# Convolution and spectral layer: other VectorE instructions in the wave stage, and a GpSimd table built in eight pieces

**Trace summary.** The page is one execution under the profiler, slowest core; times in us unless marked ns, Lnnn a source line. Parts: engine busy times, 40 slices in busy tenths (PEclk is TensorE's granted clock), DMA queues, the critical chain, the costliest instruction groups (busy, mean ns, idle before and its releaser), DMA issues. The chain is left out here.

```text
span 7488.6 us, 207232 instructions
## 1 busy us (share of the span) xinstructions
PE 5883.5 (79%) x84432; PEld 5147.5 (69%) x84432; DVE 5563.6 (74%) x12554; ACT 3418.1 (46%) x4761; POOL 1728.9 (23%) x675
## 2 busy tenths in 40 slices
PE   0018888888888888898914878778778599999999
PEld 0017777777777777787814666667667488888888
DVE  8956777777777777777799999999989555555555
ACT  0015444544444444554304767767767233333333
POOL 4712211212211222222103444444444000000000
PEclk9989999999999999999957999999999799999999
DMA  8745555555555555555302434334343466556664
GB/s 355 314 99 98 93 105 102 103 99 98 83 105 102 107 97 105 98 92 98 77 24 103 160 138 160 152 145 160 143 154 140 117 174 174 165 166 175 175 170 141
DMA packets 925195, 1004.85 MB, mean 134 GB/s; under 512 B 65070, under 2 KB 903342, under 8 KB 903470
## 3 DMA queue, kind: packets, MB, share of 16 engines
q1 hardware_dynamic: 924334, 992.40, 50.1%
HBM read 587.44 MB, written 404.82 MB: 133 GB/s over the span
## 5 line engine op out<-in xcount | busy, mean ns | idle before, releaser
L844 PE MATMUL psV<-ws,X 128*128 128x96 f16 x24768 | 1108.2, 209 | 233.5 <-issue 119.6
L844 PEld LDWEIGHTS psV<-ws,X 128*128 128x128 f16 x24768 | 1097.9, 100 | 242.6 <-issue 124.4
L803 POOL TENSOR_TENSOR X<-raw_x,X 128x2048 f16<-128x2048 f32 x192 | 683.6, 3561 | 2512.0 <-ACT raw_x L922 2512.0
L1470 PEld LDWEIGHTS psX<-HL,SB 128*128 128x128 f16 x24384 | 795.3, 100 | 364.9 <-issue 336.3
L1470 PE MATMUL psX<-HL,SB 128*128 128x64 f16 x24384 | 820.9, 196 | 248.8 <-DVE SB L1290 206.9
L934 ACT ACTIVATE halves<-psV 128x480 f32<-128x480 f32 (+2 forms) x544 | 312.6, 575 | 1296.2 <-PE psV L844 839.7
L1404 POOL TENSOR_TENSOR D<-D,stdp 128x1024 f32<-128x1024 f32 x256 | 493.5, 1928 | 979.4 <-DVE SB L1290 979.4
L859 PE MATMUL psV<-const,U 128*128 128x128 f32 x4096 | 555.6, 299 | 142.8 <-DVE U L712 118.6
L859 PEld LDWEIGHTS psV<-const,U 128*128 128x128 f32 x4096 | 539.0, 213 | 182.8 <-DVE U L712 123.2
L1681 PEld LDWEIGHTS psB<-inv,Zr 128*128 128x128 f32 x4096 | 618.2, 191 | 52.6
L1622 DVE SCALAR_TENSOR_TENSOR O<-psB,bt,hb 128x256 f32<-128x256 f32 x512 | 247.6, 484 | 514.2 <-ACT hb L1649 514.2
(11 more groups left out here) (278 smaller groups left out, 9923.8 us busy)
## 6 DMA issues: line engine op xcount, KB each, us to landing
raw_x<-in_x SPq DMA_DIRECT2D x1248, 128.0 KB, 5.1
x_in<-in_x SPq DMA_DIRECT2D x32, 4096.0 KB, 12.5
coef<-U SPq DMA_DIRECT2D x128, 1024.0 KB, 8.9
D<-coef SPq DMA_DIRECT2D x64, 2048.0 KB, 12.9
coef<-D SPq DMA_DIRECT2D x64, 2048.0 KB, 7.7
G<-coef SPq DMA_DIRECT2D x128, 1024.0 KB, 10.7
out<-O SPq DMA_DIRECT2D x128, 1024.0 KB, 4.5
raw_x<-in_x SPq DMA_DIRECT2D x160, 48.0 KB, 1.9
```

Source lines behind the costliest of these rows:

```text
L803: pool.tensor_tensor(Xs[1][:, j0:j1, 1:W + 1], raw_x[:, c % 2, 0:j1 - j0], Xs[0][:, j0:j1, 1:W + 1], ALU.subtract).then_inc(normed, 1)
L844: mm = pe.matmul(out[:, (j - j0) * NO:(j - j0 + 1) * NO], Xs[xr][:, j, h * P + dx:h * P + dx + P], ws[wr][:, dx], start=(t + dx == 0), sto ...
L1470: mm = pe.matmul(acc[:, :, b], S[:, p, 2 * (HEADS * (f % 2) + b) + q], column(moving[r][q], b), start=(q + t == 0), stop=(q + t == 3))
```

**Timings so far.**

| | before |
|---|---|
| median of 3 runs | 7503.22 us (7498.69 to 7504.29) |
| profiled execution, own time / span | 7490.51 / 7488.6 us |
| PE (TensorE) busy | 5883.5 us, 79% |
| DVE (VectorE) busy | 5563.6 us, 74% |
| ACT (ScalarE) busy | 3418.1 us, 46% |
| POOL (GpSimd) busy | 1728.9 us, 23% |

**Task.**

```python
x = x + L0(gn(x))    # per-sample mix of four 3x3 convolutions
x = x + L1(gn(x))    # spectral layer with poles
# gn: normalise by mean and variance of each of 8 groups of 2 channels, per sample
# L1:
alpha = fft2(x)
A  = 1 / (omega1 - pole1);  Bm = 1 / (omega2 - pole2)
S  = einsum('ikpq,oikp,xikq->oxik', residue, A, Bm)
r1 = einsum('biox,oxik->bkox', alpha, S)
D  = einsum('biox,oikp,xikq->bikpq', alpha, A, Bm)
r2 = einsum('bikpq,ikpq->bkpq', D, residue)
out = ifft2(r1).real + (sum over i,p,q of r2*E1*E2).real / (256*256)
```

**Modification.** In the wave stage the nine `bn_stats` of each channel group and half become two: rows 0 to 149 (taken after row groups 5 and 6) and rows 150 to 255 (taken after the last row group), so the arrays combined after them shrink from 288 to 64 elements per partition. The y half 0 of the first `wave_x` waits for row group 7, and only half 1 for row group 8. The fold of the pole sums uses element-wise adds in place of strided reductions. A cast and the small mean corrections (L674, L702) take other instruction forms. In the mixing stage each GpSimd band instruction is cut in two; the eight pieces go behind the `raw` of blocks 0, 1 and 2, and `twins` moves from the end of block 1 to the middle of block 2.

```diff
--- before.py
+++ after.py
@@ -478,6 +478,8 @@
 NGR = len(GROUPS)
 LAG_Y, LAG_E, LAG_M = 4, 6, 7
 SUM_AT = 2
+STAT_ROWS = (0, GROUPS[4][1] * RO, H)
+NSTAT = len(STAT_ROWS) - 1
 
 
 def spectral_order():
@@ -541,14 +543,14 @@
         ws = [ctx.enter_context(nc.sbuf_tensor(f"ws{r}", [P, 3, NO], F16)) for r in range(2)]
         Eb = sb("Eb", [P, 2, 2, 2, P])
         prod = sb("prod", [P, 2, 4, P])
-        part = sb("part", [P, 4, 2 * P])
+        part = sb("part", [P, 2, 4, P])
         F = sb("F", [P, 2 * P])
         Gs, Gx, rr = sb("Gs", [P, P]), sb("Gx", [P, P]), sb("rr", [P, P])
 
-        st = sb("st", [P, NG, 2, NGR, 6])
-
-        _n = NG * 2 * 2 * NGR
-        cm, sq = (part[:].rearrange("p a b -> p (a b)")[:, r * _n:(r + 1) * _n].rearrange("p (g h q) -> p g h q", g=NG, h=2) for r in range(2))
+        st = sb("st", [P, NG, 2, NSTAT, 6])
+
+        _n = NG * 2 * 2 * NSTAT
+        cm, sq = (part[:].rearrange("p a b c -> p (a b c)")[:, r * _n:(r + 1) * _n].rearrange("p (g h q) -> p g h q", g=NG, h=2) for r in range(2))
         s1, s2, mvx = sb("s1", [P, NG, 2]), sb("s2", [P, NG, 2]), sb("mvx", [P, 2, NG])
         sm = sb("sm", [P, 8, NG])
         r2 = sb("r2", [P, NG])
@@ -671,7 +673,7 @@
 
                 lk(dve.scalar_tensor_tensor(out=wb[:, 1], in0=cst(const, "centre"), scalar=cur[:, KE:KE + 1], in1=wb[:, 1],
                                             op0=ALU.mult, op1=ALU.add))
-                lk(dve.tensor_copy(ws[0][:], wb[:]))
+                lk(dve.tensor_tensor(ws[0][:], wb[:], wb[:], ALU.max))
                 dve.tensor_tensor(ws[1][:], wb[:], ws[0][:], ALU.subtract).then_inc(weights, 1)
 
             def body(n, s, last):
@@ -699,7 +701,14 @@
 
                     dve.wait_ge(z_sum, NG * n + g + 1)
                     z0 = Z[:, 0, 2 * g:2 * g + 2, 0]
-                    dve.tensor_scalar(z0, z0, sm[:, 4, g:g + 1], None, ALU.add).then_inc(z_fixed, 1)
+                    dve.tensor_tensor(z0, z0, sm[:, 4, g:g + 1].broadcast_to([P, 2]), ALU.add).then_inc(z_fixed, 1)
+
+                def rows_stats(Y, part, groups):
+
+                    for g in groups:
+                        for h in range(2):
+                            ins = dve.bn_stats(st[:, g, h, part], Y[:, h, 2 * g:2 * g + 2, STAT_ROWS[part]:STAT_ROWS[part + 1]])
+                    return ins
 
                 for q, (j0, j1) in enumerate(GROUPS):
                     rows = min(RO * j1, H) - RO * j0
@@ -713,16 +722,16 @@
                                                 psV[:, slot, 0, 0:rows * C].rearrange("p (y o) -> p y o", o=C),
                                                 halves[:, slot, 0:rows * C].rearrange("p (y o) -> p y o", o=C), op)
                     ins.then_inc(v_emptied, 1)
-                    dve.wait_ge(v_emptied, PAIRS * n + 2 + q + 1)
-                    for h in range(2):
-                        for g in range(NG):
-                            ins = dve.bn_stats(st[:, g, h, q], Y[:, h, 2 * g:2 * g + 2, RO * j0:RO * j0 + rows])
+                    if q in (5, 6):
+                        dve.wait_ge(v_emptied, PAIRS * n + 2 + 5)
+                        rows_stats(Y, 0, range(4 * (q - 5), 4 * (q - 4)))
                     if q == NGR // 2:
 
                         dve.wait_ge(r_done, n + 1)
                         dve.wait_ge(rr_stored, 16 * n + 16)
                         dve.tensor_scalar(rr[:], psS[:, P:2 * P], 0.5 / (PIX * H_SCALE), None, ALU.mult).then_inc(rr_ok, 1)
-                lk(ins)
+                dve.wait_ge(v_emptied, PAIRS * n + 2 + NGR)
+                lk(rows_stats(Y, 1, range(NG)))
                 sv = st[:].rearrange("p g h q (e v) -> p (g h) (q e) v", e=2)
                 cmv, sqv = (t.rearrange("p g h q -> p (g h) q") for t in (cm, sq))
                 lk(dve.tensor_tensor(cmv, sv[:, :, :, 0], sv[:, :, :, 1], ALU.mult))
@@ -771,12 +780,15 @@
                     mm = psM[:].rearrange("p (i c n) -> p i c n", i=4, c=2)
                     for comp in range(2):
                         wv = Wm[:, comp, 4 * q:4 * q + 4].rearrange("p i (o n) -> p i o n", o=1).broadcast_to([P, 4, 2, 64])
-                        ins = dve.tensor_tensor(prod[:, comp].rearrange("p i (c n) -> p i c n", c=2), mm, wv, ALU.mult)
+                        to = prod if q else part
+                        ins = dve.tensor_tensor(to[:, comp].rearrange("p i (c n) -> p i c n", c=2), mm, wv, ALU.mult)
                         if comp:
                             ins.then_inc(m_used, 1)
                     dve.wait_ge(m_used, 4 * n + q + 2)
-                    lk(dve.tensor_reduce(part[:, q].rearrange("p (a n) -> p a n", a=2), prod[:].rearrange("p a i n -> p a n i"), AX.X, ALU.add))
-                lk(dve.tensor_reduce(F[:], part[:].rearrange("p q n -> p n q"), AX.X, ALU.add))
+                    if q:
+                        lk(dve.tensor_tensor(part[:], part[:], prod[:], ALU.add))
+                lk(dve.tensor_tensor(prod[:, :, 0:2], part[:, :, 0:2], part[:, :, 2:4], ALU.add))
+                lk(dve.tensor_tensor(F[:].rearrange("p (a n) -> p a n", a=2), prod[:, :, 0], prod[:, :, 1], ALU.add))
                 Fr0, Fr1, Fi0, Fi1 = (F[:, 64 * k:64 * k + 64] for k in range(4))
                 dve.tensor_tensor(Gs[:, 0:64], Fr0, Fi1, ALU.subtract)
                 dve.tensor_tensor(Gx[:, 64:], Fr0, Fi1, ALU.subtract)
@@ -849,10 +861,10 @@
                 for kind, g, h in ORDER:
                     if kind == "wave_x":
                         q = NGR + g
-                        if g == 0:
-                            pe.wait_ge(v_emptied, PAIRS * n + 2 + NGR)
                         pe.wait_ge(v_emptied, PAIRS * n + q + 1)
                         for yh in range(2):
+                            if g == 0 and yh:
+                                pe.wait_ge(v_emptied, PAIRS * n + 2 + NGR)
                             for i in range(2):
                                 for half in range(2):
                                     a = 256 * i + P * half
@@ -1258,7 +1270,7 @@
 
             def twins(g, s):
 
-                dve.wait_ge(band_half, 4 * g + 4)
+                dve.wait_ge(band_half, 8 * g + 8)
                 v = bd[s][:].rearrange("p b s k (a c i) -> p b s c k a i", a=4, c=2)
                 first = isinstance(g, int) and g == 0
                 for part in range(2):
@@ -1323,8 +1335,8 @@
                         if not end:
                             low(*nxt, x)
                             spread(NU * g + u + 1, u + 1, x)
-                    if u == 1 and not last:
-                        twins(g + 1, 1 - s)
+                            if (u, x) == (2, 0) and not last:
+                                twins(g + 1, 1 - s)
 
             for_samples(dve, body)
 
@@ -1389,13 +1401,14 @@
         def _(pool):
             pool.sem_inc(mixed, 4)
             pool.sem_inc(s_filled, 4)
-            mark = same[:].rearrange("p (a o i) -> p a o i", a=1, o=1).broadcast_to([P, C, 4, 16])
-
-            def band(g, s, part, c):
-
-                v = bd[s][:, part, 0].rearrange("p k (a c i) -> p c k a i", a=4, c=2)[:, c]
-                src = A16[c][:, part, :, bass.ds(4 * g, 4)].rearrange("p k (a o) -> p k a o", o=1)
-                pool.tensor_tensor(v, src.broadcast_to([P, C, 4, 16]), mark, ALU.mult).then_inc(band_half, 1)
+            mark = same[:].rearrange("p (a o i) -> p a o i", a=1, o=1).broadcast_to([P, C // 2, 4, 16])
+
+            def band(g, s, piece):
+
+                part, c, k0 = piece // 4, piece // 2 % 2, C // 2 * (piece % 2)
+                v = bd[s][:, part, 0, k0:k0 + C // 2].rearrange("p k (a c i) -> p c k a i", a=4, c=2)[:, c]
+                src = A16[c][:, part, k0:k0 + C // 2, bass.ds(4 * g, 4)].rearrange("p k (a o) -> p k a o", o=1)
+                pool.tensor_tensor(v, src.broadcast_to([P, C // 2, 4, 16]), mark, ALU.mult).then_inc(band_half, 1)
 
             def raw(g, s, u, x):
 
@@ -1403,18 +1416,20 @@
                 v = half_block(g, s, u, x)
                 pool.tensor_tensor(v, v, stdp[:].rearrange("p (n o) -> p n o", o=1).broadcast_to([P, B, 32]), ALU.mult).then_inc(raw_ok, 1)
 
-            for part in range(2):
-                for c in range(2):
-                    band(0, 0, part, c)
+            for piece in range(8):
+                band(0, 0, piece)
+            pieces = {(0, 0): (0,), (0, 1): (1, 2), (1, 0): (3,), (1, 1): (4, 5), (2, 0): (6,), (2, 1): (7,)}
 
             def body(g, s, last):
                 for u in range(NU):
                     for x in range(2):
                         raw(g, s, u, x)
-                        if u < 2 and not last:
-                            if u + x == 0:
-                                pool.wait_ge(s_filled, 4 + 16 * g)
-                            band(g + 1, 1 - s, u, x)
+                        if last:
+                            continue
+                        if u + x == 0:
+                            pool.wait_ge(s_filled, 4 + 16 * g)
```

(2 more changed lines are left out.)

**Estimate beforehand.** It took the wave stage as bound by one chain per sample and the mixing stage by VectorE. From 7503 us, 27 us (wave) and 10 us (mixing, net 0.3 us a group) come off, damped a little: 7472 us, range 7420 to 7525.

**Effect.** Slower: a run takes 1.7% more time than it did.

The kernel takes 7628.50 us after the change (median of 3 runs, 7622.12 to 7646.11), 1.0173 times the time before, 95% interval [1.0157, 1.0188]: 125 us longer. The profiled execution took 7628.5 us.

A forecast was written before the change was run, and what follows sets the result against it.

The forecast's parts named there:

- the late table: Mixing stage: `twins` ends about 5.5 us later, and 1.4 us of the added wait comes through in each group.
- the half pieces: Mixing stage: GpSimd is through, or nearly, when VectorE's negation comes in most halves, returning 1.7 us or more a group.
- the wave stage: Between convolution's end and scale: second `wave_x` reaches VectorE about 0.9 us earlier, 27 us over 32 samples.
- sums of VectorE: Wave stage: `bn_stats` should take 0.38 us for 300 elements and 0.29 us for 212.
- The way to a slower end: Late table costs 3 us a group, pieces return only 1 us: mixing 64 us more, wave 27 us less, about 7540 us.

**Why the prediction was wrong.**

It forecast 7472 us, faster; the kernel takes 7628.5 us. The main cause is the table's second half (`twins`), written half a block later: moved alone, in the kernel as it was, it made the kernel 102 us slower (7603.7 against 7501.8 us). The wave stage's part alone cost 28 us (7530.1 us), and half pieces alone nothing (ratio 0.9998 [0.9988, 1.0008]). The three add up to 128 us, and 125 were measured. Each of the forecast's three terms was off by about as much: the late table was to cost 45 us (1.4 us in 32 groups) and cost 102; the half pieces were to give 54 us (1.7 us a group) and gave nothing; the wave stage was to give 27 us (its 0.9 us in 32 samples are 29) and cost 28.

- **The late table was seen, and its price was too low.** The prediction had `twins` ending 5.5 us later and let 1.4 us of that through in each group, since VectorE had about as much other work in hand. That step failed. With the move alone the table came 5.5 and 6.9 us later in alternate groups (medians, from the group's start), and the cost was 102 / 32 = 3.2 us a group. VectorE ran out of work: in the trace with the move alone it idles 8.0 us in a group and not 4.3, and the groups are 3.5 us longer. TensorE now waits 5.9 us a group for the table and not 0.35, and 3.5 us for VectorE's `spread` and not 6.4.

  So TensorE had been running ahead of VectorE, and that lead also covered gaps of TensorE's own at the turn of the loop, which stand in the trace before too (3.25, 2.15 and 2.79 us at one turn; 3.13 and 4.60 us at one after). With the lead gone more of them reach VectorE: after the whole change one instruction there waits 72 us for TensorE in 1200 us (54 before). The pairs of groups show it: the group that begins at the loop's turn went from 59.5 to 64.1 us (medians), the other from 53.7 to 55.6.

  Behind the wait the 96 matmuls of `coefficients` take 4.57 us and not 3.0 in the trace; how the 3.2 us divide between the wait and these slow matmuls stays open. With extra matmuls ahead of the wait the kernel took 7620.4 us, but they made `coefficients` late in every second group.

- **Half pieces were to give VectorE 1.7 us or more a group; they gave nothing.** The prediction expected a half piece to be over, or nearly, when VectorE's negation (L1283 before, L1295 after) comes. The timeline after shows one half of a block, GpSimd and VectorE:

```profile
4717.72 1.91 POOL L1417 TENSOR_TENSOR D<-D,stdp 128x1024 f32<-128x1024 f32 x1 [2.35 <-DVE SB L1302]
...
4718.99 1.71 DVE L1293 TENSOR_TENSOR HL<-D,HL 128x1024 f16<-128x1024 f32 x1
...
4719.59 2.04 POOL L1411 TENSOR_TENSOR bd<-A,same 128x512 f16<-128x512 f16 x1
4720.74 1.17 DVE L1295 TENSOR_SCALAR HL<-HL 128x1024 f16<-128x1024 f16 x1
```

  `raw` ends at 4719.63, and the piece begins there by its row, but takes 2.04 us, where the shortest pieces take 1.05: the times fit if it does its work when L1293 has ended, at 4720.70, and L1295 comes right then and waits for it (1.17 us; 0.43 alone). So shorter pieces meet the negation more often: after the change it takes 1.17 us in 171 of 256 halves, before it took 2.04 us in 93, and 0.43 us in all others. The Trainium skill, "SBUF — State Buffer", section "SBUF: two separate sides", says that VectorE and GpSimd share a pair of ports that the instruction that starts first locks for its whole length, on VectorE's side those in a faster mode or with two SBUF inputs, while the other engine is blocked. By that rule the work of GpSimd is only moved between VectorE's instructions, and the trace agrees: with half pieces alone the negation gained 2.3 us a group and the copies behind it lost 2.6 us.

- **The wave stage's sums of VectorE were right; the chain they stood for was not.** `bn_stats` took 0.38 and 0.29 us, as forecast. VectorE was to be through with the second `wave_x` 0.9 us earlier; it was by 0.54 us (11.68 against 12.22 us after the convolution's end, averaged over 28 samples). But the scale was written 1.25 us later (20.10 against 18.85 us). The step that failed was to take TensorE's `wave_x` at one price and look at VectorE alone. TensorE starts earlier, comes sooner to the point where VectorE has not freed the buffers, idles 3.7 us there, and the next three `wave_x`, on which the scale hangs, run at a granted clock of 0.71 and not 1.00. The stretch from 9.5 to 15.3 us after the convolution's end, in which they fall, was under 0.9 in 27 of 32 samples (in none before), and there the scale came 20.3 us after the convolution's end, in the other five 18.6 us. Two runs show the cause: with the first `wave_x` held back as before, the rest of the wave part took 7478.9 us, 51 us less than the wave part as it is and 23 us less than the kernel before; with 14 extra matmuls in the gap, whose output nobody reads, it took 7430.3 us; in both no sample had the slow stretch there. Of the second run's gain of 100 us, 45 us go with the earlier scale. So the new VectorE instructions are worth having, and the split wait took more back than they gave.

- **The way to a slower end that the prediction named is the one that came.** It was a late table with 3 us a group and two pieces in a half that hold the negation, 7540 us in all. Its table term was about right (3.2 us measured). But it still counted 1 us a group back from the pieces, where nothing came, and 27 us less from the wave stage, which took 28 us more; so the kernel ended 88 us above those 7540.

**What to carry to other kernels.**

Before work is moved later on the engine that sets the pace, look at who reads its result and how far that reader runs ahead: its lead pays for gaps elsewhere, so the price of losing it can be more than the one wait that shows. Cutting an instruction that blocks another engine in two need not shorten the block: here it only moved (2.3 us a group gained at one instruction, 2.6 lost at another). Less work, or work put where the other engine waits anyway, might; no run here tried it. And an engine that is allowed to start earlier may only idle earlier: see what its clock is when the work on the chain comes.

**What the runs showed of the hardware.**

- 14 float32 matmuls of 128x128 whose output nobody reads, put into a gap of 3.7 us, made the wave part 100 us faster (7530.1 to 7430.3 us); by the traces 45 us go with the scale coming earlier at a granted clock of 1.00 and 32 us with a shorter convolution; why that is shorter, and the rest of the gain, stay open.
- The cast of the weights, 288 elements a partition, had taken 4.07 us beside an instruction of GpSimd of 3.95 us that began 0.04 us ahead of it in 31 of 32 samples; in the other one it took 0.31 us. As a `max` of the tile with itself it begins 0.08 us ahead of GpSimd and takes 0.46 us, but the subtraction behind it, 0.46 us before, now takes 4.08 us: the wait moved one instruction on.
- Around the turn of the mixing loop TensorE shows gaps of 3.13 and 4.60 us without a releaser. The Trainium skill, "Runtime: NRT & Kernel Launch", section "Instruction fetch mechanics", says that a taken branch to code outside the two pages at hand stalls the engine until that code is fetched. The place of the first gap agrees with that. The second comes 20 matmuls later, and another of 2.77 us lies in the middle of the body, behind 65 of the 96 matmuls of one `coefficients`, where the kernel's text has no branch; no run here tested what they are.
